# First group of an image: three of four convolutions and the products dt*x on VectorE, GpSimd starting with its drives

**Trace summary.** How to read it: one execution, slowest core, us unless ns; L and a number is a source line. 1 busy time by engine, 2 the same in 40 slices (tenths; PEclk the granted TensorE clock), 3 DMA queues, 4 the chain that set the end, 5 groups by cost and what they waited for, 6 DMA issues and landing times.

```text
span 17546.1 us, 171799 instructions
## 1 busy us (share of the span) xinstructions
PE 11733.7 (67%) x56864; PEld 7961.5 (45%) x56864; DVE 16020.0 (91%) x10840; ACT 11686.7 (67%) x16979; POOL 13525.1 (77%) x6660
## 2 busy tenths in 40 slices
PE   4757757577584875748758487574775747757477
PEld 2535535345353553535535355353553535535355
DVE  7998989989899898998989999899998989989899
ACT  6676666766666666666666666666666666666666
POOL 4958959589595895959959599595995959959599
PEclk7979979798797987979879798797987979879798
DMA  2434524345243452434524345243452534524344
GB/s 86 162 115 144 167 91 162 111 147 166 92 162 108 150 166 93 162 105 154 163 95 161 103 156 165 93 162 100 159 165 93 163 97 161 169 90 164 97 161 152
DMA packets 1344248, 2372.26 MB, mean 135 GB/s; under 512 B 148712, under 2 KB 282216, under 8 KB 1335160
## 3 DMA queue, kind: packets, MB, share of 16 engines
q1 hardware_dynamic: 1343352, 2361.27, 42.3%
HBM read 2284.41 MB, written 76.28 MB: 135 GB/s over the span
## 4 chain that ended last, share of the span: by engine, by line
POOL 32%; DVE 27%; issue 18%; ACT 14%; PE 7%; DMA 2%; SPq 0%; DVEq 0%; POOLq 0%; ACTq 0%
POOL drive L1123 22%; DVE psum L1317 9%; DVE prod L1317 8%; ACT arena L883 6%; DVE arena L1223 6%; POOL prod L1113 5%; ACT psum L1032 2%; POOL arena L1097 2%; PE psum L680 2%; POOL xT L1139 2%; ACT L824 1%; DMA arena<-x 1%; ACT arena L895 1%; PE psum L602 1%; ACT arena L966 1%
## 5 line engine op out<-in xcount | busy, mean ns | idle before, releaser
L1123 POOL TENSOR_TENSOR drive<-arena 128x1024 f32<-128x1024 f32 x4096 | 9568.0, 2363 | 279.1 <-DVE psum L1317 203.1
L1032 ACT ACTIVATE psum<-arena,amat 128x512 f32<-128x512 f32 x8192 | 5319.5, 681 | 3726.3 <-DVE prod L1329 2888.0
L1317 DVE TENSOR_TENSOR_SCAN psum<-psum,drive 128x1024 f32<-128x1024 f32 x2816 | 6427.8, 2283 | 424.2 <-POOL drive L1123 281.6
L764 PE MATMUL psum<-ident,prod 128*128 128x128 f32 x32768 | 4540.0, 294 | 1395.1 <-DVE prod L1329 1394.5
L764 PEld LDWEIGHTS psum<-ident,prod 128*128 128x128 f32 x32768 | 4093.5, 153 | 2654.7 <-DVE prod L1329 2064.5
L1329 DVE TENSOR_TENSOR prod<-psum,arena 128x1024 f32<-128x1024 f32 x2816 | 3445.1, 1223 | 325.7 <-DVE psum L1317 9.3
L1113 POOL TENSOR_TENSOR prod<-prod,arena 128x1024 f32<-128x1024 f32 x1280 | 3013.5, 2354 | 573.4 <-DVE prod L1317 573.1
L1317 DVE TENSOR_TENSOR_SCAN prod<-psum,drive 128x1024 f32<-128x1024 f32 x1280 | 2920.5, 2282 | 369.1 <-ACT psum L1032 360.2
L1139 POOL TENSOR_TENSOR xT<-xT,arena 128x512 f32<-128x512 f32 x256 | 314.2, 1269 | 2631.2 <-DVE arena L1255 2631.2
L1223 DVE CUSTOM_DVE_ANT_0 arena<-arena 128x4096 f32<-128x4096 f32 x512 | 2248.5, 4422 | 67.2 <-ACT arena L883 55.4
L883 ACT ACTIVATE arena<-arena,nm,x1c 128x4096 f32<-128x4096 f32 x512 | 1941.9, 3793 | 234.6 <-DVE nm L1217 107.2
(11 more groups left out here) (133 smaller groups left out, 11119.5 us busy)
## 6 DMA issues: line engine op xcount, KB each, us to landing
arena<-bc_rows SPq DMA_DIRECT2D x8192, 256.0 KB, 3.6
arena<-x SPq DMA_DIRECT2D x256, 256.0 KB, 8.5
arena<-x_rows SPq DMA_DIRECT2D x64, 1024.0 KB, 6.6
out<-osb SPq DMA_DIRECT2D x256, 256.0 KB, 3.9
bc_rows<-arena SPq DMA_DIRECT2D x128, 64.0 KB, 2.9
win<-win_t SPq DMA_DIRECT2D x1, 1024.0 KB
x01t<-x_rows SPq DMA_DIRECT2D x64, 8.0 KB, 1.9
x_rows<-raw SPq DMA_DIRECT2D x32, 24.0 KB
```

The costliest lines, as they stand in the source:

```text
L764: last = nc.tensor.matmul(ybank[:, kk, m * P:(m + 1) * P], prod[:, w % SLOTS, kk, m * P:(m + 1) * P], ident[:], start=False, stop=(w % NS ...
L1032: nc.scalar.activation(hbank[:, w % 2, kk, :], dt_sb[:, q, k, :], ACT.Exp, scale=amat[:, k, s:s + 1]).then_inc(s_da, 1)
L1123: nc.gpsimd.tensor_tensor(drive[:, (n * PAIRS + w) % DRIVES, :, :], u_sb[:, q, 2 * half:2 * half + 2, :], b_sb[:, w % 4:w % 4 + 1, :].to_b ...
L1317: nc.vector.tensor_tensor_scan(wide(state), wide(decay), wide(drive[:, (n * PAIRS + w) % DRIVES, :, :]), 0.0, ALU.mult, ALU.add).then_inc( ...
```

**Old kernel.**

- time, median of 3: 17549.51 us
- time of the profiled execution: 17547.84 us
- span of its trace: 17546.1 us
- granted TensorE clock, mean: 0.853
- VectorE busy: 16020.0 us (91%)
- GpSimd busy: 13525.1 us (77%)
- TensorE busy, ScalarE busy: 11733.7 us, 11686.7 us (67% each)

**Computes.**

```python
xz = jnp.einsum('btc,ec->bte', xr, W_in)
xc, z = jnp.split(xz, 2, axis=-1)                  # 512 channels each
xp = jnp.pad(xc, ((0, 0), (D_CONV - 1, 0), (0, 0)))
xw = jnp.stack([xp[:, k:k + T, :] for k in range(D_CONV)], axis=-1)
xc = silu(jnp.einsum('btdk,dk->btd', xw, conv_w) + conv_b)   # four taps
x_dbl = jnp.einsum('btd,ed->bte', xc, W_xproj)     # 16 dt inputs, B and C rows
dt = softplus(jnp.einsum('btr,dr->btd', dt_in, W_dt) + b_dt)
dA = jnp.exp(jnp.einsum('btd,ds->btds', dt, A))    # 16 states
dBu = jnp.einsum('btd,bts->btds', dt * xc, Bm)     # u = dt * xc, drive = u * B
# h = dA_t * h + dBu_t ; y_t = sum over states of h * C_t
```

**Patch.** In the first group of each image VectorE makes the convolutions of blocks 0, 1 and 3, TensorE that of block 2 alone. The four products of dt and x move from GpSimd to VectorE, ahead of its first scan; GpSimd makes only the small writes of the first steps, and then its drives. Counts of semaphores follow. Later groups are as before.

```diff
+DVE_CONVS = (0, 1, 3)
...
 def conv_count(n):
-            return b * (NG * DK - 2) + (g * DK - 2 if g else 0)
+            return b * (NG * DK - len(DVE_CONVS)) + (g * DK - len(DVE_CONVS) if g else 0)
...
 # TensorE, prologue
                 for i in range(DK):
                     x_and_conv(n, q, psum[:, i, :], i)
-                convolve(n, 0, psum[:, 4, :])
                 convolve(n, 2, psum[:, 6, :])
...
 # ScalarE, prologue
                 for i in range(DK):
-                    if i % 2:
-                        act.wait_ge(s_cvv, (n // NG) * (2 * TAPS) + TAPS * (i // 2 + 1))
+                    if i in DVE_CONVS:
+                        act.wait_ge(s_cvv, convs_by_vector_engine(n, i) + TAPS)
                     else:
-                        act.wait_ge(s_cvf, conv_count(n) + (i // 2 + 1))
+                        act.wait_ge(s_cvf, conv_count(n) + 1)
                     nc.scalar.activation(xc_sb[:, q, i, :], psum[:, 4 + i, :], ACT.Silu, ...)
...
 # GpSimd
             def make_u(n, q, i):
                 pool.wait_ge(s_dt, n * DK + (i + 1))
                 nc.gpsimd.tensor_tensor(u_sb[:, q, i, :], dt_sb[:, q, i, :], xc_sb[:, q, i, :],
                                         ALU.mult).then_inc(s_u, 1)
+                first_steps(n, q, i)
+
+            def first_steps(n, q, i):
                 pool.wait_ge(s_u, n * DK + (i + 1))
                 nc.gpsimd.tensor_tensor(seq(dt_sb[:, q, i, :])[:, :, 0:1], half_big[:], half_big[:],
                                         ALU.add).then_inc(s_dtz, 1)
...
                 for i in range(DK):
-                    make_u(n0, 0, i)
+                    first_steps(n0, 0, i)
                 step(n0, 0, True, False)
...
 # VectorE
                 layer0(b)
-                for i in (1, 3):
+                for i in DVE_CONVS:
                     convolve(n0, i)
+                for i in range(DK):
+                    dve.wait_ge(s_dt, n0 * DK + (i + 1))
+                    nc.vector.tensor_tensor(u_sb[:, 0, i, :], dt_sb[:, 0, i, :], xc_sb[:, 0, i, :],
+                                            ALU.mult).then_inc(s_u, 1)
                 step(n0, 0, False, None)
```

More of the change, by code:

```diff
@@ L359, in conv_count, with convs_by_vector_engine @@
             b, g = divmod(n, NG)
-            return b * (NG * DK - 2) + (g * DK - 2 if g else 0)
+            return b * (NG * DK - len(DVE_CONVS)) + (g * DK - len(DVE_CONVS) if g else 0)
+        def convs_by_vector_engine(n, i):
+            return (n // NG) * (len(DVE_CONVS) * TAPS) + TAPS * DVE_CONVS.index(i)
         def yg_slot(q, k):
@@ L945, in project @@
                     act.wait_ge(s_xcf, n * DK + (i + 1))
-                    act.wait_ge(s_cvf, conv_count(n - 1) + (i + 1 if n % NG != 1 else i // 2 + 1))
-                    if n % NG == 1 and i % 2:
-                        act.wait_ge(s_cvv, (n // NG) * (2 * TAPS) + TAPS * (i // 2 + 1))
+                    if n % NG != 1:
+                        act.wait_ge(s_cvf, conv_count(n - 1) + (i + 1))
+                    elif i in DVE_CONVS:
+                        act.wait_ge(s_cvv, convs_by_vector_engine(n - 1, i) + TAPS)
+                    else:
+                        act.wait_ge(s_cvf, conv_count(n - 1) + 1)
                     nc.scalar.activation(raw[:, i, :, TAPS - 1:], seq(pbank[:, 0, :]), ACT.Copy).then_inc(s_raw, 1)
@@ L1280, in convolve @@
                 for tap in range(1, TAPS):
-                    dve.wait_ge(s_cvv, (n // NG) * (2 * TAPS) + TAPS * (i // 2) + tap)
+                    dve.wait_ge(s_cvv, convs_by_vector_engine(n, i) + tap)
                     nc.vector.scalar_tensor_tensor(out=acc, in0=raw[:, i, :, tap:tap + T], scalar=cw[:, i, tap:tap + 1],
```

**Forecast.** The prediction took TensorE's chain to bound each image's prologue; 3.4 to 5.5 us saved in each of sixteen images gave 55 to 88 us, of which it took 59, for 17490 us, range 17455 to 17520.

**Outcome.** The kernel needs nearly the same time, 0.29% less.

The kernel takes 17500.3 us (median of nine runs, 17491.17 to 17507.35) against 17549.51 us before: 49.2 us less, 3.1 us for each of the sixteen images. The ratio is 0.9971, its 95% interval 0.9963 to 0.9980, which is 35 to 65 us. The profiled execution took 17491.17 us, its span 17489.4 us.

A forecast was written before the change was run, and what follows sets the result against it.

The forecast's parts named there:

- TensorE bounds the prologue: Each image's first group: up to the first drive the longest chain is TensorE, its two convolutions taking 7.03 us.
- about 3.5 us leave its chain: TensorE in the prologue: one convolution removed, half of 7.03 us; SiLU, projections and softplus come about 3.4 us earlier.
- VectorE has the room for a third convolution and four products: Prologue: VectorE idles 8.68 us before its first convolution, 17.57 after its last; the added convolution takes about 3.1 us.
- The way to a slower kernel that was named: VectorE ends the prologue, running some 6 us late: 2.5 us an image added, near 17590 us; chance of slower 0.03.
- the first scan comes about 5.5 us earlier: Prologue: four products of 1.27 us leave GpSimd's queue, so first drive and scan come about 5.5 us earlier.
- not all of these 2.5 us would stay: Step 0 hangs on z projection, `normalise` and next x projection, which gain only 3.4 us; image gain likely near that.
- 59 us forecast: Whole kernel: sixteen images times 3.4 to 5.5 us give 55 to 88 us; 59 taken.

The follow-up runs named there:

- the full change and half of z: Full change, with the second half of the z projection's sum left out for each image's first group: 17444.14 us, ratio 0.9938 against the kernel before.
- the convolution alone and half of z: Third convolution on VectorE, products dt*x on GpSimd, first group's z projection without its second half: 17470.9 us, ratio 0.9953 against the kernel before.

**Why the prediction was right.**

The main cause of the 49.2 us is the one convolution that TensorE no longer makes. In each image's prologue TensorE is the chain, and its two convolutions of 3.44 us each became one. With that part of the change alone the kernel took 17497.22 us, as fast as the full change's 17500.3; with the products alone it took 17548.88 us, where the kernel before took 17553.03 beside it, no difference clear of the noise.

Point by point:

- That TensorE bounds the prologue, and that about 3.5 us leave its chain: right. The copy of the dt, B and C projection came 3.79 us earlier in the mean of sixteen images. Of that 0.38 us is not the change's: the x projection ahead of the convolutions took 9.51 instead of 9.89 us in this trace, because TensorE's clock rose sooner in some of its images (in the first, a mean granted clock of 0.77 and 9.26 us, against 0.72 and 9.84 before). Without it, 3.41.
- That VectorE has the room for a third convolution and four products: right. The third convolution ends with ScalarE's SiLU hardly waiting (0.26 us), and TensorE's next matmuls follow without a gap. The products took 0.69 us each, all 64 within 0.691 to 0.694 us, so nothing held them up. The way to a slower kernel that was named, VectorE as the end of the prologue, did not occur.
- That the first scan comes about 5.5 us earlier: 6.33 in the mean, of which the convolution is 3.41, the shorter x projection 0.38 and the products 2.54.
- That not all of these 2.5 us would stay, and the gain lie near the convolution's, because the next scans hang on the z projection, `normalise` and the next group's x projection: right, and shown. At the fifth scan the kernel with the products on GpSimd is only 0.06 us behind. Cutting the z projection by 3.4 us brought the second scan's wait for its decays from 1.86 us to none, and the kernel to 17444.14 us. With the same cut and the products back on GpSimd it was 17470.9 us: once z no longer holds the scans, the products are worth 26.8 us, 1.7 an image; as the kernel stands they are worth nothing that could be measured.
- The size: 59 us forecast, 49.2 measured, with the interval of 35 to 65 us holding both. The forecast took 3.7 us an image, a little of the early drives' 2.5 included; none of it was kept, and the convolution's 3.4 times sixteen is 55. The two traces show that much: the next image begins 3.45 us earlier, and the spans differ by 56.7 us. Whether the 6 us from there to the medians' 49.2 are more than noise is not shown.

TensorE's clock moves the single events, but explains little of the size. In five of the sixteen images, against one before, it rose later in the first step. That is to be seen in the first image, in 16 us from the first matmul of the next group's x projection on (stretch and its length; busy time, with the number of instructions, of TensorE, its weight loads, VectorE, ScalarE and GpSimd; granted clock; DMA share and GB/s). Before:

```profile
287.05:303.05 16.00, 14.62 (x65) 8.86 (x66) 14.49 (x9) 8.19 (x14) 15.57 (x7) 0.90 0.41 142
```

and after:

```profile
282.05:298.05 16.00, 15.31 (x61) 10.12 (x62) 12.18 (x8) 7.16 (x12) 12.06 (x6) 0.70 0.32 99
```

TensorE made 61 matmuls at a mean clock of 0.70, where it had made 65 at 0.90. Ahead of both stretches it had stood idle for 4.86 us, waiting for ScalarE's copies of z. In the five images the way from the fourth scan to the fifth took 4.9 to 5.2 us instead of 3.6, which is the 0.37 us that the mean loses between these two scans.

But the same five images had begun with the shorter x projections, 8.5 to 9.3 us instead of 9.5 to 10.2, which is most of the 0.38 us that the mean had gained ahead of the convolutions. The two go together in the other kernels too: in each trace the images with a slow skip connection are just those with an x projection under 9.3 us (one before, four with the convolution alone, three with the products alone, two with the full change and half of z, none with the convolution alone and half of z). Counted from the prologue's start, the five images reach the fifth scan at 44.13 us and the other eleven at 43.65, and the first step at 136.34 and 135.92. Four such images more than before thus cost about 1.7 us of the whole time (an estimate: four times 0.42).

The clock records of this trace hold two values, 0.5 and 1.0 of the full clock, and the 16 matmuls of the skip connection took 1.95 us in eleven images and 3.15 to 3.53 in five. The Trainium skill ("TensorE: Matmul & The Clock Gate", "What's actually happening") says that the clock has two levels, 1.2 and 2.4 GHz, and that how many matmuls run at the lower one after a kernel's start differs from run to run of the same kernel. The trace agrees on the two levels; the spread that it shows is one between the images of a single execution.

What stays open: the kernel with the convolution alone and the full change differ by less than their intervals, so whether the products cost or bring a few us could not be told.

**What to carry to other kernels.**

Two changes in one stage need not add: each is worth what it takes off the chain that ends last, and what serves another engine's first instruction can be lost at the next place where the chains meet. So follow a head start past the first instruction that it frees, to the fourth or fifth, and look there for waits on an engine that did not get faster. An engine that is 91% busy over the whole kernel can still take work for nothing in a stage where it waits: here VectorE, which had waited 17.57 us, took on a convolution and four products, and its first scan came sooner. And where an event moves by less than a microsecond in the mean, look whether a clock that rose sooner at one place rose later at the next: here 0.38 us gained and 0.37 us lost came mostly from the same images.

**What was not expected of the hardware.**

The lengths of the images spread more than the change is large: after, the intervals between images lie from 1085.7 to 1092.3 us, before from 1091.3 to 1093.0. The clock is little of it: in the images where the sixteen skip-connection matmuls fall into the lower clock the fifth scan follows the fourth 1.3 to 1.7 us later, but most of that had been gained in the x projection, and 0.4 us is left at the first step. More of the spread lies behind the first scan of the last step, from where the next image began after 302.5 to 308.7 us (305.7 to 308.0 before); its cause was not traced. The one profiled execution is off the median by 9 us (17491.17 against 17500.3), a fifth of what is to be explained; the means over sixteen images, and the medians, had to be taken together.
